# A graph network kernel: third-layer h of element 1 turned by VectorE and DMAs instead of TensorE

### Which function is being tuned?

```python
h = maximum(_layernorm(x), 0)
x = x + L0_gnn(h, adj, ...)            # layers 0 and 1: softmax attention
h = maximum(_layernorm(x), 0)          # (x - mean) / sqrt(var + 1e-5); this is layer 2's h
x = x + L1_gnn(h, adj, ...)            # layers 2 and 3

# one layer of L1_gnn
m_left  = einsum('bsh,oh->bso', h, W_left[l])
m_right = einsum('bsh,oh->bso', h, W_right[l])
u_left  = einsum('bih,bjh->bij', h, m_left) / sqrt(H)
u_right = einsum('bih,bjh->bij', h, m_right) / sqrt(H)
u = u_left * adj_tri + u_left * diag_mask + u_right * swapaxes(adj_tri, 1, 2)
attention = exp(u) * adj / (sum(exp(u) * adj, axis=2) + 1e-10)
ctx = matmul(attention, einsum('bsh,oh->bso', h, W_lin[l]) + b_lin[l])
h = relu(_layer_norm(ctx, ln_a[l], ln_b[l]))
```

### Which lines change?

`(1, 2)` is put into `MOVED`, so TensorE's transposes of it and their banks go. The turn by VectorE (`turn_h`) comes in F(0,2) behind the first exp-weighting, the 16 DMAs (`move_h`) follow it, and ScalarE and GpSimd make the parts as for the other moved ones. The residuals of (1, 1) come at products 3, 3, 4, 4 of E(0,2) instead of all at 5; the statistics of x come at the end of E(0,2) instead of in tiles 0 and 1 of F(0,2); the root, the offset and ScalarE's normalisation come earlier in F(0,2). In the first product of E(1,2) the terms with the low part of h come last, so that only they wait for it.

```diff
-GAIN_AT, RESID_AT = (0, 1, 1, 2), (5, 5, 5, 5)
+GAIN_AT, RESID_AT = (0, 1, 1, 2), {("E", 0, 2): (3, 3, 4, 4), ("E", 1, 3): (5, 5, 5, 5)}
...
-MOVED = ((0, 1), (1, 1), (0, 3), (1, 3))
-MOVE_IN = {("F", 1, 0): (0, 1), ("F", 0, 1): (1, 1), ("E", 1, 2): (0, 3), ("E", 0, 3): (1, 3)}
+MOVED = ((0, 1), (1, 1), (0, 3), (1, 3), (1, 2))
+MOVE_IN = {("F", 1, 0): (0, 1), ("F", 0, 1): (1, 1), ("F", 0, 2): (1, 2), ("E", 1, 2): (0, 3), ("E", 0, 3): (1, 3)}
...
+    def pooled(b, l):
+
+        return l % 2 == 1 or (b, l) in MOVED
...
                     if kind == "M":
                         side, oc = divmod(i, NC)
+                        low_last = i == 0 and l == 2 and (b, l) in MOVED
                         if i == 0:
                             pe.wait_ge(hthi_done.sem, hthi_done.at((b, l, NC - 1)))
-                            pe.wait_ge(htlo_done[l].sem, htlo_done[l].at((b, l, NC - 1)))
+                        if i == 0 and not low_last:
+                            pe.wait_ge(htlo_done(b, l).sem, htlo_done(b, l).at((b, l, NC - 1)))
...
+                        if low_last:
+                            ins = split_product_late(dst[:, :], terms, lambda: pe.wait_ge(htlo_pooled.sem, htlo_pooled.at((b, l, NC - 1))))
+                        else:
+                            ins = split_product(dst[:, :], terms)
+                        ins.then_inc(full["M"].sem, 1)
...
                         act.activation(hthi[b][:, c, :], src, ACT.Relu, **affine).then_inc(hthi_done.sem, 1)
-                        if l % 2:
+                        if pooled(b, l):
                             r = relu_done.index[(b, l, c)]
...
                     for t in TILES:
-                        if t == NT - 1 and (s, b, l) in STATS_IN:
+                        if t == 1 and (s, b, l) in STATS_IN:
                             normalise_x(STATS_IN[(s, b, l)])
...
                 for t in tiles:
-                    dve.wait_ge(norm_done.sem, norm_done.at((b, l - 1, t)))
+                    if l == 2:
+                        dve.wait_ge(xnorm_done.sem, xnorm_done.at((b, 1, t)))
+                    else:
+                        dve.wait_ge(norm_done.sem, norm_done.at((b, l - 1, t)))
                     dve.transpose(turned[:, :, t, :], n[:, t, :].rearrange("p (k r) -> p k r", r=Q)).then_inc(turned_done.sem, 1)
...
                         for t in TILES:
-                            if guest and RESID_AT[t] == i:
+                            if guest and RESID_AT[(s, b, l)][t] == i:
                                 residual(*guest, t)
+                        if (s, b, l) == ("E", 0, 2) and i == 2 * NC - 1:
+                            for t in TILES:
+                                stats_x(1, 1, t)
+                            aggregate_x(1, 1, TILES)
...
-                        if beside is not None and t < 2:
-                            for tile in TILES[2 * t:2 * t + 2]:
-                                stats_x(beside, 1, tile)
-                            if t == 1:
-                                aggregate_x(beside, 1, TILES)
-                        if beside is not None and t == 2:
+                        if beside is not None and t == 0:
                             offset_x(beside, 1, TILES)
+                        if beside is not None and t == 1:
+                            turn_h(1, 2)
...
-                if s == "T" and l % 2:
+                if s == "T" and pooled(b, l):
                     for c in range(NC):
...
                     for t in TILES:
-                        if t == 2 and beside is not None:
+                        if t == 0 and beside is not None:
                             root_x(beside, 1, TILES)
```

More of the change, by code:

```diff
@@ L182, in program @@
     H_PARTS = [(b, l, i) for s, b, l in ORDER if s == "T" for i in range(NT if (b, l) == FIRST else NC)]
+    def pooled(b, l):
+        return l % 2 == 1 or (b, l) in MOVED
+    POOLED = [(b, l, i) for s, b, l in ORDER if s == "T" and pooled(b, l) for i in range(NC)]
     ROW_KEYS = keys("F", SOFT, NT)
@@ L279, in program @@
         w_split = signal("w_split", range(len(MATRICES)))
-        relu_done = signal("relu_done", keys("T", (1, 3), NC))
+        relu_done = signal("relu_done", POOLED)
         turned_done = signal("turned_done", [(b, l, t) for s in ORDER for b, l in [MOVE_IN.get(s, (0, 0))] if s in MOVE_IN for t in TILES])
@@ L283, in program @@
         hthi_done = signal("hThi_done", H_PARTS)
-        htlo_even = signal("hTlo_even_done", [key for key in H_PARTS if key[1] % 2 == 0])
-        htlo_odd = signal("hTlo_odd_done", keys("T", (1, 3), NC))
-        htlo_done = {l: htlo_odd if l % 2 else htlo_even for l in BOTH}
+        htlo_direct = signal("hTlo_direct_done", [key for key in H_PARTS if not pooled(*key[:2])])
+        htlo_pooled = signal("hTlo_pooled_done", POOLED)
         max_done = signal("max_done", MAX_KEYS)
@@ L366, in program, with htlo_done @@
                    "D": dlo_done, "UA": left_done, "UB": right_done, "C": ctx_done}
+        def htlo_done(b, l):
+            return htlo_pooled if pooled(b, l) else htlo_direct
         def emptied(kind, b, l, i):
             if kind == "T":
-                return relu_done if l % 2 else htlo_even
+                return relu_done if l % 2 else htlo_direct
             if kind == "C" and l in SOFT:
@@ L552, in row_lo @@
                 if first and row < 2:
-                    pe.wait_ge(htlo_even.sem, htlo_even.at((b, l, row + 2)))
+                    pe.wait_ge(htlo_direct.sem, htlo_direct.at((b, l, row + 2)))
                 for c in range(NC):
                     if row == 0 and not first:
-                        pe.wait_ge(htlo_done[l].sem, htlo_done[l].at((b, l, c)))
+                        pe.wait_ge(htlo_done(b, l).sem, htlo_done(b, l).at((b, l, c)))
                     pe.matmul(out, hthi[b][:, c, to], blocks_of(htlo[b][:, c, :], row), start=False, stop=False)
@@ L650, in run @@
                         dst = open_bank(job)
-                        split_product(dst[:, :], [(whi[:, w, c, cols], wlo[:, w, c, cols], hthi[b][:, c, :], htlo[b][:, c, :])
-                                                  for c in range(NC)]).then_inc(full["M"].sem, 1)
+                        terms = [(whi[:, w, c, cols], wlo[:, w, c, cols], hthi[b][:, c, :], htlo[b][:, c, :]) for c in range(NC)]
+                        if low_last:
[3 more added lines that the diff above has]
+                        ins.then_inc(full["M"].sem, 1)
                     if kind == "B":
@@ L841, in run @@
                         act.activation(hthi[b][:, c, :], src, ACT.Relu, **affine).then_inc(hthi_done.sem, 1)
-                        if l % 2:
+                        if pooled(b, l):
                             r = relu_done.index[(b, l, c)]
                             if r >= HRING:
-                                act.wait_ge(htlo_odd.sem, r - HRING + 1)
+                                act.wait_ge(htlo_pooled.sem, r - HRING + 1)
                             act.activation(htf[:, r % HRING, :], src, ACT.Relu, **affine).then_inc(relu_done.sem, 1)
@@ L999, in first_lo @@
                 dve.scalar_tensor_tensor(out=htlo[0][:, :, cols], in0=first_tile(source_of("T", *FIRST, t)), scalar=0.0,
-                                         in1=hthi[0][:, :, cols].bitcast(F32), op0=ALU.max, op1=ALU.subtract).then_inc(htlo_even.sem, 1)
+                                         in1=hthi[0][:, :, cols].bitcast(F32), op0=ALU.max, op1=ALU.subtract).then_inc(htlo_direct.sem, 1)
             def row_max(b, l, t):
@@ L1221, in run @@
                     normalise_input(1, TILES)
-                if s == "T" and l % 2 == 0 and (b, l) != FIRST:
+                if s == "T" and not pooled(b, l) and (b, l) != FIRST:
                     for c in range(NC):
@@ L1225, in run @@
                         dve.scalar_tensor_tensor(out=htlo[b][:, c, :], in0=source_of("T", b, l, c)[:, :], scalar=0.0,
-                                                 in1=hthi[b][:, c, :].bitcast(F32), op0=ALU.max, op1=ALU.subtract).then_inc(htlo_even.sem, 1)
+                                                 in1=hthi[b][:, c, :].bitcast(F32), op0=ALU.max, op1=ALU.subtract).then_inc(htlo_direct.sem, 1)
                 if s == "E" and not soft:
@@ L1515, in run @@
                         pool.tensor_tensor(htlo[b][:, c, :], htf[:, relu_done.index[(b, l, c)] % HRING, :], hthi[b][:, c, :].bitcast(F32),
-                                           ALU.subtract).then_inc(htlo_odd.sem, 1)
+                                           ALU.subtract).then_inc(htlo_pooled.sem, 1)
                 if s == "F" and (b, l) == FIRST:
```

### Where does the old version spend its time?

One profiled execution on the slowest core, in us unless ns is written; L12 is line 12 of the kernel. 1 busy time (PEld: TensorE's weight loads), 2 busy tenths in 40 slices (PEclk: granted clock), 3 DMA queues, 4 the chain that ended last, 5 costly groups with the idle time before them and its releaser, 6 DMA issues.

```text
span 317.3 us, 4942 instructions; the slowest of 8 cores (316.2 to 317.3 us)
## 1 busy us (share of the span) xinstructions
PE 308.4 (97%) x1764; PEld 293.7 (93%) x1764; DVE 237.7 (75%) x634; ACT 147.7 (47%) x275; POOL 143.5 (45%) x160
## 2 busy tenths in 40 slices
PE   8999999999999999999999999999999999999992
PEld 5799999999999999999988999899998999889991
DVE  5589996795979996999978866465665555568765
ACT  3663414674077454729043290523755238152542
POOL 3363031129010236946624473704795058274645
PEclk9999999999999999999999999999999999999998
DMA  5999950220650212000221000012000210002002
GB/s 131 262 243 287 278 177 1 52 50 9 151 66 1 69 33 72 5 0 21 88 69 51 0 2 0 0 39 64 0 19 8 57 45 0 2 1 99 2 0 99
DMA packets 18280, 20.25 MB, mean 64 GB/s; under 512 B 1872, under 2 KB 16208, under 8 KB 18256
## 3 DMA queue, kind: packets, MB, share of 16 engines
q1 hardware_dynamic: 17968, 19.54, 23.8%
q10 hardware_dynamic: 288, 0.39, 0.3%
HBM read 15.21 MB, written 1.57 MB: 53 GB/s over the span
## 4 chain that ended last, share of the span: by engine, by line
PE 88%; DMA 4%; DVE 3%; POOL 2%; ACT 1%; issue 1%; DVEq 0%; POOLq 0%; ACTq 0%
PE bank L517 77%; DMA wraw<-in_L_gnn_Wl 2%; PE bank L557 2%; PE bank L558 2%; PE bank L546 2%; DMA x<-in_x 1%; POOL wlo L1412 1%; PE bank L621 1%; PE bank L584 1%; PE bank L690 1%; POOL hs L1467 1%; DVE bank L1023 1%; DVE e L1028 1%; PE bank L717 0%; PE bank L719 0%
## 5 line engine op out<-in xcount | busy, mean ns | idle before, releaser
L517 PE MATMUL bank<-whi,hThi 128*128 128x384 f32 x192 | 65.1, 339 | 0.6 <-POOL wlo L1412 0.5
L517 PE MATMUL bank<-whi,hTlo 128*128 128x384 f32 x192 | 64.5, 336 | 0.0
L517 PE MATMUL bank<-wlo,hThi 128*128 128x384 f32 x192 | 64.5, 336 | 0.0
L1412 POOL TENSOR_TENSOR wlo<-wraw,whi 128x1152 fp32r<-128x1152 f32 x12 | 32.1, 2678 | 20.8 <-ACT whi L746 20.8
L517 PEld LDWEIGHTS bank<-whi,hThi 128*128 128x128 f32 x192 | 36.1, 188 | 1.3 <-POOL wlo L1412 0.7
L517 PEld LDWEIGHTS bank<-wlo,hThi 128*128 128x128 f32 x192 | 36.1, 188 | 0.2
L851 ACT ACTIVATE vhi<-bank 128x512 fp32r<-128x512 f32 x24 | 14.2, 594 | 47.3 <-PE bank L517 47.3
L517 PEld LDWEIGHTS bank<-whi,hTlo 128*128 128x128 f32 x192 | 36.1, 188 | 0.0
L1543 POOL TENSOR_TENSOR e<-e,lower 128x128 f32<-128x128 f32 x16 | 11.4, 713 | 41.5 <-DVE e L1312 27.3
L517 PE MATMUL bank<-hThi,wlo 128*128 128x512 f32 x72 | 28.4, 394 | 0.0
L517 PE MATMUL bank<-hThi,whi 128*128 128x512 f32 x72 | 28.4, 394 | 0.0
(11 more groups left out here) (191 smaller groups left out, 794.7 us busy)
## 6 DMA issues: line engine op xcount, KB each, us to landing
hTlo<-turned SPq DMA_DIRECT2D x64, 48.0 KB, 1.9
adjT<-in_adj_t SPq DMA_DIRECT2D x2, 1024.0 KB, 13.7
adj<-in_adj SPq DMA_DIRECT2D x2, 1024.0 KB, 18.5
x<-in_x SPq DMA_DIRECT2D x7, 192.0 KB, 7.8
out_dram<-x SPq DMA_DIRECT2D x7, 192.0 KB, 1.9
wraw<-in_L_gnn_Wl SPq DMA_DIRECT2D x2, 576.0 KB, 13.6
wraw<-in_L_gnn_Wr SPq DMA_DIRECT2D x2, 576.0 KB, 12.3
wraw<-in_L_gnn_Ws SPq DMA_DIRECT2D x2, 576.0 KB, 12.0
```

What stands on the lines that cost most here:

```text
L517: ins = pe.matmul(dst, a, c, start=(k == 0), stop=(k == last))
L1412: pool.tensor_tensor(wlo[:, slot(l, s)], wraw[:, k % RAW_SLOTS], whi[:, slot(l, s)].bitcast(F32), ALU.subtract).then_inc(w_split.sem, 1)
```

### What were the times without the change?

| | |
|---|---|
| time, median of 3 | 318.72 us |
| time of the profiled execution | 319.19 us |
| its span | 317.3 us (cores: 316.2 to 317.3) |
| TensorE (PE) busy | 308.4 us, 97% |
| VectorE (DVE) busy | 237.7 us, 75% |
| ScalarE (ACT) busy | 147.7 us, 47% |
| GpSimd (POOL) busy | 143.5 us, 45% |
| TensorE in the chain that ended last | 88% |
| all waits of TensorE in the view of waits | 1.5, 0.5 and 0.4 us |
| granted TensorE clock | 0.995 to 0.998 of full speed |

### What was predicted before the run?

TensorE was taken to set the time, busy for 97% of the span. With 1.3 us removed and 0.1 + 0.5 + 0.6 = 1.2 us of new waits, about -0.1 us, the forecast was 318.6 us, between 317.2 and 319.8.

### Did it help?

The kernel now needs 0.86% more time.

The changed kernel takes 321.19 us (median of 5 runs; one run of 340.06 us, with two cores at a granted clock of 0.88, is left out of the ratio), the kernel before 318.84 us (5 runs): ratio 1.0086, 95% interval 1.0060 to 1.0112.

The account below looks back on a forecast made before the run.

Parts of the forecast that it names:

- 1.2 us of new waits: TensorE's waits: 0.1 us in the scores stage, then 0.5 for high and 0.6 for low parts of h.
- TensorE loses 1.2 to 1.4 us of transposes: Before E(1,2): twelve transposes of element 1's third-layer h go, saving 1.2 us, at most 1.4 with weight loads.
- The moved residuals cost 0.1 us of waiting for the last low part of the left and right products: Residuals in E(0,2) put that low part 0.7 us later, to 173.0, just where TensorE asks: 0.1 us waiting.
- The last VectorE transpose ends near 181.7 us: In F(0,2): first scores and exp near 178.6, ScalarE's normalisation to 181.1, last VectorE transpose to about 181.7 us.
- The issues and landing take 11.2 us, so the move ends at 192.9: DMAs behind VectorE's transposes: sixteen issues at 0.6 us each and a 1.9 us landing end at about 192.9.
- ScalarE needs 0.8 us for each of six half parts, 0.7 us apart: After the DMAs: half parts of 0.8 us overlapping to 0.7, third high part at 196.5, float copy at 197.2.
- GpSimd's last subtraction starts when its float copy is there: Low parts of h: float copy there at 197.2, GpSimd's last subtraction of 1.3 us ends at 198.5.
- TensorE waits 0.5 us for the high parts and 0.6 for the low ones: First product of E(1,2): 0.5 us waiting, six of nine products to 197.9, then 0.6 us waiting.
- Nothing else reaches the end: Rest of the kernel: the other engines have slack later, so no further effect on the time.
- the sum: TensorE's balance: 1.3 us removed against 0.1 + 0.5 + 0.6 = 1.2 us of new waits, about -0.1 us.
- The slower ending: DMA issues take longer (longest 1.96 us), chain ends 1.4 us later: 320.0 us; slower by over 0.3% had 0.18.

### Why was the prediction wrong?

The forecast was 318.6 us, no change: 1.3 us of transposes saved, 1.2 us of new waits. Measured were 321.19 against 318.84 us. The main cause: the new way to h (VectorE's transposes, sixteen DMA issues, ScalarE, GpSimd) ends later than forecast, and TensorE waits for it twice, which makes its stages 1.18 us longer for the high parts of h and 1.06 us for the low ones; with half of the sixteen DMAs left out, both waits vanish and the kernel takes 318.38 us against 318.62 before the change. A third lengthening of 1.17 us comes from the residuals that were moved among the left and right products of element 0. Against these stand 1.23 us saved: 1.18 + 1.06 + 1.17 - 1.23 = 2.18 us, by the median of the 8 cores.

Step by step:

- *TensorE loses 1.2 to 1.4 us of transposes.* Right: the stage was 1.23 us long and is gone.
- *The moved residuals cost 0.1 us of waiting for the last low part of the left and right products.* Wrong. The forecast had that low part 0.7 us later, which fits residuals at 0.49 us each, as where nothing else ran (four in 1.96 us). Moved forward, the first two run beside GpSimd's offset additions and take 0.77 and 1.37 us; the last low part comes 1.8 us later, TensorE waits 0.9 us, and the stage is 1.17 us longer. VectorE of the changed kernel, core 0:

```profile
169.19 2.06 DVE L1081 SCALAR_TENSOR_TENSOR x<-hs,x 128x384 f32<-128x384 f32 x2
```

  With only the residuals, statistics and normalisation forward and TensorE's transposes kept, the kernel took 319.66 us, 1.04 us over before; with the residuals alone put back in the changed kernel, the scores stage was 10.48 us, as long as before.
- *The last VectorE transpose ends near 181.7 us.* Nearly: on core 4 it ends at 181.8. Counted from the start of the left and right products of element 0, which stands at another time in each trace, it is 0.4 us later than forecast on core 0.
- *The issues and landing take 11.2 us, so the move ends at 192.9.* This is the step that failed most. Sixteen issues were priced at 0.6 us each and 1.9 us to land, which already makes 11.5 and not 11.2 us. The issues start 0.64 us apart, since about 0.04 us lies between two, and one to three of the fifteen distances are 0.9 to 2.4 us. On core 0 the move took 13.6 us until ScalarE's first high part at 195.09 us, on core 4 it took 14.4:

```profile
181.80 12.72 SPq L443 DMA_DIRECT2D hTlo<-turned  x16
```

```profile
196.22 0.63 ACT L856 ACTIVATE hThi<-hTlo 128x512 fp32r<-128x512 f32 x1 [7.20 <-DMA hTlo<-turned]
```

  The trace of the kernel before had this already, in a move of the same sixteen DMAs for another h (core 6, timeline of the DMA queue). In its 32 moves, four on each core, 9.7 to 12.3 us lie between the first start and the last, where fifteen times 0.6 us are 9.0:

```profile
209.09 11.79 SPq L434 DMA_DIRECT2D hTlo<-turned  x16
```

- *ScalarE needs 0.8 us for each of six half parts, 0.7 us apart.* Wrong the other way: 0.61 us, 0.52 apart. The rows it was read from are transpositions with a gain and an offset, which this one has not. Up to the third high part this gave back 0.9 us of the 2.4 to 3.2 us lost on the DMAs. All told, on core 0 that part came 1.9 us later than forecast: 0.4 us from the transposes, 2.4 from the DMAs, less 0.9.
- *GpSimd's last subtraction starts when its float copy is there.* Wrong: ScalarE now delivers a pair of parts each 1.04 us, GpSimd starts a subtraction each 1.25 us, and the last one starts 0.55 us after its copy is there. Core 0:

```profile
196.39 3.77 POOL L1534 TENSOR_TENSOR hTlo<-hTf,hThi 128x512 fp32r<-128x512 f32 x3 [6.84 <-ACT hTf L862]
```

- *TensorE waits 0.5 us for the high parts and 0.6 for the low ones.* It idles 1.06 and 0.68 us on core 0. The first would have been longer, had TensorE not come later itself, by its wait in the scores stage. A wait costs more than its idle time, though: the stages are 1.25 us longer there for the first and 1.05 for the second. Without a wait a product of 0.39 us starts every 0.23 us, so it overlaps with the next; across a wait it does not, and the first product behind the wait takes 0.51 us. The prediction had no term for that; over the three waits of core 0 it is 0.8 us.
- *Nothing else reaches the end.* Wrong in a way that the changed kernel hides. Without half of the DMAs and with the residuals back, no wait for h and none for the left and right products was left, yet the kernel took 318.62 us, exactly as before: TensorE now comes to the context products 1.23 us sooner, while VectorE's own transposes (2.28 us in the scores stage) have put the low parts of the values 0.5 to 0.8 us later than before, and the context stage is 1.31 us longer (TensorE idles 0.37 and 0.39 us, and each of the two restarts costs 0.2 to 0.3 us more). Only when VectorE's transposes and the other DMAs were left out too did most of the saving show: 317.64 against 318.57 us.

In the terms of the sum, the wait for the left and right products was 1.07 us too small, the two waits for h 1.14 us together, and the saving 0.07 us too large: 2.28 us. The slower ending that the forecast described, the issues being longer and TensorE waiting for all of it, at 320.0 us, is the mechanism that came true; it lacked the slower residuals and the price of restarting.

The costs also don't add up. The residuals cost 1.04 us where TensorE kept its transposes, but putting them back in the changed kernel gave 0.1 to 0.3 us (320.86 us), because TensorE then reaches the next wait earlier. And putting the low parts of h last, the third part of the change, is what helps: without it the kernel took 323.82 us, of which an estimated 1 us is the order and the rest a lower clock of TensorE, which fell on six of the eight cores after an idle gap of 2.3 to 3.2 us.

### What carries over to other kernels?

Work taken from the engine that sets the time is a gain only if all that comes next is ready that much earlier; here 1.23 us of transposes had covered part of the making of the values' low parts, so ask for each operand of the next stages when it is ready and when it would be wanted. Price a chain of many small DMAs from one issue's start to the next, with its worst pauses and on the worst core, not by the median issue. An operation moved beside another engine's work does not keep its old duration, and each wait of TensorE costs more than it shows as idle, here 0.2 to 0.4 us.

### What was not expected of the hardware?

- *VectorE and GpSimd slow each other.* A residual (two inputs in SBUF) takes 0.54 to 0.55 us alone, and 0.77 and 1.37 us while GpSimd adds offsets in SBUF; GpSimd's last addition takes 1.33 us in place of 1.01. VectorE's low parts, which read one input from PSUM, stay at 0.68 us through all of it. The Trainium skill, page "SBUF — State Buffer", section "Who interferes with whom", says that a VectorE instruction with two SBUF inputs contends with a GpSimd instruction that reads SBUF, and that one with at most one such input, outside the modes that use two ports, does not; this trace agrees, with the 1.37 and the 0.68 us.
- *Pauses between DMA issues.* The first nine issues of this move start 0.64 us apart; then one distance is 1.0 us on every core, and up to two more are 0.9 to 2.4 us. Core 1 had no other than the first, its sixteen starts span 9.8 us, and its context stage took 8.62 us instead of the median's 9.77. With only eight issues left in the move, no distance is over 0.66 us on any core. What makes the pauses was not tried. Nor was issuing part of the move from ScalarE's queue. The Trainium skill, page "DMA: Bandwidth & Descriptors", section "Rules for kernel authors", says that spreading DMAs over issuing engines brings no bandwidth and saves only issue time; here issue time is 11.6 of core 0's 13.6 us, but no run shows the split.
- *The clock falls after a short wait.* On core 4 of the changed kernel TensorE idled 1.86 us, ran a few products at 0.39 us and then some at 0.63: the granted clock was 0.50, the level of 1.2 GHz, from 200 to 202 us. Its left and right products took 14.51 us against 13.66 on the others, and this core, with 321.1 us, was the slowest of that execution. The other cores, with waits up to 1.14 us there, kept 2.4 GHz. With the low parts of h not last the clock fell on six cores after one gap of 2.3 to 3.2 us and stayed up on two after 2.76 and 2.96 us; no run here separates what decides. The rows of core 4, the granted clock being the third number from the end:

```profile
198.00:200.00 2.00, 1.02 (x4) 0.88 (x5) 1.93 (x7) 2.00 (x4) 2.00 (x3) 0.96 0.03 12
200.00:202.00 2.00, 1.89 (x5) 0.98 (x5) 0.05 (x1) 0.51 (x1) 2.00 (x3) 0.50 0.00 0
202.00:204.00 2.00, 2.00 (x8) 1.58 (x7) 0.00 (x0) 0.60 (x1) 2.00 (x2) 0.69 0.00 0
```
